# Self-attention's q and k made transposed from stationary weight chunks, with rope on VectorE alone

### What is the reference?

```python
def _apply_rope(x, cos, sin):
    xe, xo = (x[..., 0::2], x[..., 1::2])
    re = xe * cos - xo * sin
    ro = xe * sin + xo * cos
    return jnp.stack([re, ro], axis=-1).reshape(x.shape)
...
q = (hidden_states @ Wq).reshape(b, s, H, D).transpose(0, 2, 1, 3)
k = (hidden_states @ Wk).reshape(b, s, HKV, D).transpose(0, 2, 1, 3)
v = (hidden_states @ Wv).reshape(b, s, HKV, D).transpose(0, 2, 1, 3)
q = _apply_rope(q, cos, sin)
k = _apply_rope(k, cos, sin)
qg = q.reshape(b, HKV, G, s, D)
scores = jnp.einsum('bkgqd,bkpd->bkgqp', qg, k) * scale
scores = jnp.where(causal, scores, jnp.float32(-1e+30))
probs = jax.nn.softmax(scores, axis=-1)
out = jnp.einsum('bkgqp,bkpd->bkgqd', probs, v).reshape(b, H, s, D)
```

### Which lines change?

q and k are no longer made by rows and then transposed: each 128-column chunk of the weights is the stationary operand and the normalised latents are streamed, so that q and k come out with their dimensions on partitions. The weights are reordered on the host so that the even and the odd dimensions of rope lie in separate chunks, and the angles are laid out as dimension by token. The ten transposes, their copies and GpSimd's part of rope go away. VectorE makes both products over all 1280 columns, with cos in slot 16 and with sin in slot 17, and the difference and the sum (640 columns each) in slot 18. ScalarE spreads the rotated keys into `k_diag` with four copies of 32 partitions. A similarity is now made of two matmuls over 64 partitions, for the even and the odd dimensions, accumulated; the matmuls of the two `part`s (partitions 0 to 63 and 64 to 127, each with a PSUM bank of its own) alternate. The tail is changed in the same way, with GpSimd still making its part of rope there.

```diff
-CONSTS = [("ident", 128), ("cos", HEAD_DIM // 2), ("sin", HEAD_DIM // 2), ("mask", TOKENS), ("rank", EXPERTS)]
+CONSTS = [("ident", 128), ("cos", TOKENS), ("sin", TOKENS), ("mask", TOKENS), ("rank", EXPERTS)]
...
-A_FRONT = [(10, "y"), (12, "h1t"), (13, "q0"), (14, "k"), (15, "v"), (18, "tr0"), (19, "tr2"), (20, "s0")]
-B_FRONT = [(13, "q1"), (18, "tr1"), (20, "s1")]
+A_FRONT = [(10, "y"), (12, "h1t"), (13, "q0"), (14, "k"), (15, "v"), (20, "s0")]
+B_FRONT = [(13, "q1"), (20, "s1")]
...
-                        if it.front and i == 15:
-
-                            pool.wait_ge(a_drained, it.a("k"))
-                            even, odd, cos, sin = rotations()
-                            nc.gpsimd.tensor_tensor(rope[2], even, sin, ALU.mult).then_inc(rope_pool_step, 1)
-                            nc.gpsimd.tensor_tensor(rope[3], odd, cos, ALU.mult).then_inc(rope_pool_step, 1)
-                        if it.front and i == 16:
-                            odd = rotations()[1]
-                            pool.wait_ge(rope_pool_step, 2 * r + 2)
-                            pool.wait_ge(rope_dve_step, 2 * r + 1)
-                            nc.gpsimd.tensor_tensor(odd, rope[2], rope[3], ALU.add).then_inc(rope_odd_ready, 1)
...
+                def spread_keys(rows_of):
+
+                    for k in range(KV_HEADS):
+                        on, at = slice(32 * k, 32 * k + 32), TOKENS * (k % 2)
+                        last = nc.scalar.copy(k_diag[on, :, :, at:at + TOKENS],
+                                              rows_of[on, :, :, 4, :])
+                    return last
...
-                        nc.scalar.copy(qk_row[:, 0:512], bank_a[:, :]).then_inc(a_drained, 1)
+                        nc.scalar.copy(qk_by_parity[:, 0, :, 0:4, :], bank_a[:, :].rearrange("p (c b n) -> p b c n", b=2, n=TOKENS)).then_inc(a_drained, 1)
                         act.wait_ge(b_filled, it.b("q1"))
-                        nc.scalar.copy(qk_row[:, 512:1024], bank_b[:, :]).then_inc(b_drained, 1)
+                        nc.scalar.copy(qk_by_parity[:, 1, :, 0:4, :], bank_b[:, :].rearrange("p (c b n) -> p b c n", b=2, n=TOKENS)).then_inc(b_drained, 1)
                     if it.front and i == 15:
                         act.wait_ge(a_filled, it.a("k"))
-                        nc.scalar.copy(qk_row[:, INNER:], bank_a[:, 0:KV_HEADS * HEAD_DIM]).then_inc(a_drained, 1)
+                        nc.scalar.copy(qk_by_parity[:, :, :, 4, :], bank_a[:, 0:256].rearrange("p (two b n) -> p two b n", two=2, b=2)).then_inc(a_drained, 1)
...
-                        by_row = q_t[:, :, :, :].rearrange("p b c n -> p c b n")
-                        act.wait_ge(a_filled, it.a("tr0"))
-                        nc.scalar.copy(by_row[:, 0:4, :, :],
-                                       bank_a[:, :].rearrange("p (c b n) -> p c b n", c=4, b=2)).then_inc(a_drained, 1)
-                        act.wait_ge(b_filled, it.b("tr1"))
-                        nc.scalar.copy(by_row[:, 4:8, :, :],
-                                       bank_b[:, :].rearrange("p (c b n) -> p c b n", c=4, b=2)).then_inc(b_drained, 1)
-                    if it.front and i == 20:
-                        act.wait_ge(a_filled, it.a("tr2"))
-                        for half in range(2):
-                            on = slice(64 * half, 64 * half + 64)
-                            last = nc.scalar.copy(k_diag[on, :, :, on],
-                                                  bank_a[on, 0:256].rearrange("p (k b n) -> p b k n", k=2, b=2))
-                        last.then_inc(a_drained, 1)
+                        act.wait_ge(rope_even_ready, r + 1)
+                        act.wait_ge(rope_odd_ready, r + 1)
+                        spread_keys(qk_by_parity).then_inc(k_diag_ready, 1)
...
-                    if it.front and 16 <= i <= 17:
-
-                        even, odd, cos, sin = rotations()
+                    if it.front and 16 <= i <= 18:
+
+                        even, odd, _, _ = rotations()
+                        both = flat_qk.rearrange("p (c n) -> p c n", n=TOKENS)
+                        by_cos, by_sin = (shared[:, 1280 * k:1280 * k + 1280].rearrange("p (c n) -> p c n", n=TOKENS) for k in range(2))
                         if i == 16:
                             dve.wait_ge(a_drained, it.a("k"))
-                            nc.vector.tensor_tensor(rope[1], odd, sin, ALU.mult).then_inc(rope_dve_step, 1)
+                            nc.vector.tensor_tensor(by_cos, both, const("cos").unsqueeze(1).broadcast_to([128, 20, TOKENS]), ALU.mult).then_inc(rope_dve_step, 1)
+                        elif i == 17:
+                            nc.vector.tensor_tensor(by_sin, both, const("sin").unsqueeze(1).broadcast_to([128, 20, TOKENS]), ALU.mult).then_inc(rope_dve_step, 1)
                         else:
-                            nc.vector.tensor_tensor(rope[0], even, cos, ALU.mult).then_inc(rope_dve_step, 1)
                             dve.wait_ge(rope_dve_step, 2 * r + 2)
-                            dve.wait_ge(rope_pool_step, 2 * r + 2)
-                            nc.vector.tensor_tensor(even, rope[0], rope[1], ALU.subtract).then_inc(rope_even_ready, 1)
+                            nc.vector.tensor_tensor(even, by_cos[:, 0:10, :], by_sin[:, 10:20, :], ALU.subtract).then_inc(rope_even_ready, 1)
+                            nc.vector.tensor_tensor(odd, by_sin[:, 0:10, :], by_cos[:, 10:20, :], ALU.add).then_inc(rope_odd_ready, 1)
...
+                def transposed(ps, w, which):
+
+                    for n, c in enumerate(which):
+                        last = nc.tensor.matmul(ps[:, n * 128:(n + 1) * 128], w[:, c * 128:(c + 1) * 128], h_t[0][:, :], start=True, stop=True)
+                    return last
+
+                def similarities(q, banks, begins, filled):
+
+                    for c in range(2):
+                        for b in range(2):
+                            for two in range(2):
+                                for part in range(2):
+                                    on = slice(64 * part, 64 * part + 64)
+                                    ends = two == 1 if begins else (two == 1 and c == 1 and b == 1)
+                                    last = nc.tensor.matmul(banks[part][:, (2 * c + b) * 128:(2 * c + b + 1) * 128],
+                                                            q[on, two, b, 2 * c:2 * c + 2, :].rearrange("p c n -> p (c n)"),
+                                                            k_diag[on, two, b, :], start=begins and two == 0, stop=ends)
+                                    if c == 1 and b == 1 and two == 1:
+                                        last.then_inc(filled[part], 1)
...
-                        nc.tensor.matmul(bank_a[:, :], h_t[0][:, :], wq[:, 0:512], start=True, stop=True).then_inc(a_filled, 1)
+                        transposed(bank_a, wq, range(0, 4)).then_inc(a_filled, 1)
                         use_b(it, "q1")
-                        nc.tensor.matmul(bank_b[:, :], h_t[0][:, :], wq[:, 512:1024], start=True, stop=True).then_inc(b_filled, 1)
+                        transposed(bank_b, wq, range(4, 8)).then_inc(b_filled, 1)
                     if i == 14:
                         use_a(it, "k")
-                        nc.tensor.matmul(bank_a[:, 0:KV_HEADS * HEAD_DIM], h_t[0][:, :], wk, start=True, stop=True).then_inc(a_filled, 1)
+                        transposed(bank_a, wk, range(0, 2)).then_inc(a_filled, 1)
                     if i == 15:
                         use_a(it, "v")
                         for b in range(2):
                             last = nc.tensor.matmul(bank_a[:, 256 * b:256 * b + 256], h_twice[:, b, :, :].rearrange("p two n -> p (two n)"), wv,
                                                     start=True, stop=True)
                         last.then_inc(a_filled, 1)
-                    if i == 18:
-                        pe.wait_ge(rope_even_ready, r + 1)
-                        pe.wait_ge(rope_odd_ready, r + 1)
-                        for ps, use, filled, name, c0 in ((bank_a, use_a, a_filled, "tr0", 0), (bank_b, use_b, b_filled, "tr1", 4)):
-                            use(it, name)
-                            for c in range(c0, c0 + 4):
-                                last = nc.tensor.transpose(ps[:, (c - c0) * 128:(c - c0 + 1) * 128], qk_row[:, c * 128:(c + 1) * 128], ident)
-                            last.then_inc(filled, 1)
-                    if i == 19:
-                        use_a(it, "tr2")
-                        for c in range(2):
-                            last = nc.tensor.transpose(bank_a[:, c * 128:(c + 1) * 128], qk_row[:, (CHUNKS + c) * 128:(CHUNKS + c + 1) * 128], ident)
-                        last.then_inc(a_filled, 1)
                     if i == 20:
                         use_b(it, "s1")
                         use_a(it, "s0")
-
-                        for part, (ps, filled) in enumerate(((bank_a, a_filled), (bank_b, b_filled))):
```

(131 more changed lines are left out.)

### What did one profiled run look like?

One profiled execution on the slowest core, in us unless ns is written; L12 is line 12 of the kernel. 1 busy time (PEld: TensorE's weight loads), 2 busy tenths in 40 slices (PEclk: granted clock), 3 DMA queues, 4 the chain that ended last, 5 costly groups with the idle time before them and its releaser, 6 DMA issues.

```text
span 1590.3 us, 22932 instructions
## 1 busy us (share of the span) xinstructions
PE 1553.9 (98%) x7926; PEld 1264.5 (80%) x7926; DVE 1366.2 (86%) x2617; ACT 1145.4 (72%) x1482; POOL 730.9 (46%) x708
## 2 busy tenths in 40 slices
PE   7999999999999999999999999999999999999996
PEld 6877788887878878787887878878888788878875
DVE  6888998979889798997979989798897989988784
ACT  5676777777777776777767777777777767777762
POOL 4554633555534554444546434555344545434212
PEclk9999999999999999999999999999999999999997
DMA  3111110011110011110111110111110111000000
GB/s 127 59 38 35 38 35 20 21 36 39 35 40 29 8 39 37 38 35 2 38 37 38 35 39 2 37 38 35 40 35 3 38 37 39 35 11 8 17 1 4
DMA packets 21109, 50.72 MB, mean 32 GB/s; under 512 B 4185, under 2 KB 12674, under 8 KB 20610
## 3 DMA queue, kind: packets, MB, share of 16 engines
q1 hardware_dynamic: 20994, 49.25, 9.4%
HBM read 47.95 MB, written 1.17 MB: 31 GB/s over the span
## 4 chain that ended last, share of the span: by engine, by line
PE 62%; DVE 24%; ACT 8%; issue 5%; DMA 0%; POOL 0%; ACTq 0%; POOLq 0%; DVEq 0%
PE out_ps L1379 22%; PE score_ps L1379 22%; DVE p_lo L982 9%; DVE expo L1249 4%; PE bank_a L1580 4%; ACT p_hi L777 2%; PE bank_b L1455 2%; PE bank_a L1649 2%; DVE xh_lo L1007 2%; DVE xt_lo L1001 1%; PE bank_b L1567 1%; DVE q_lo L1033 1%; ACT L900 1%; ACT L840 1%; DVE att L1210 1%
## 5 line engine op out<-in xcount | busy, mean ns | idle before, releaser
L900 ACT ACTIVATE expo<-score_ps 128x1024 f32<-128x1024 f32 (+1 forms) x416 | 427.8, 1028 | 269.0 <-PE score_ps L1379 266.9
L982 DVE TENSOR_TENSOR p_lo<-expo,p_hi 128x1024 fp32r<-128x1024 f32 (+1 forms) x416 | 543.8, 1307 | 12.5 <-ACT p_hi L777 12.1
L777 ACT CAST p_hi<-expo 128x1024 fp32r<-128x1024 f32 (+1 forms) x416 | 434.2, 1044 | 42.1 <-PE out_ps L1379 20.3
L1249 DVE TENSOR_SCALAR expo<-expo 128x1024 f32<-128x1024 f32 (+1 forms) x416 | 332.7, 800 | 92.1 <-ACT expo L900 91.9
L290 POOL TENSOR_SCALAR ctx<-ctx,neg_mean,rstd 128x127 f32<-128x127 f32 (+1 forms) x416 | 344.1, 840 | 3.7
L1379 PE MATMUL score_ps<-q_hi,xt_hi 128*128 128x512 f32 x830 | 292.9, 434 | 0.0
L1379 PE MATMUL out_ps<-p_hi,xh_hi 128*128 128x512 f32 (+1 forms) x832 | 264.9, 399 | 7.0 <-DVE p_lo L982 4.9
L1379 PE MATMUL score_ps<-q_lo,xt_hi 128*128 128x512 f32 x830 | 259.0, 393 | 0.0
L1379 PE MATMUL out_ps<-p_lo,xh_hi 128*128 128x512 f32 (+1 forms) x832 | 258.2, 391 | 0.0
L1379 PE MATMUL score_ps<-q_hi,xt_lo 128*128 128x512 f32 x830 | 257.8, 392 | 0.0
L1379 PE MATMUL out_ps<-p_hi,xh_lo 128*128 128x512 f32 (+1 forms) x832 | 257.5, 391 | 0.0
(11 more groups left out here) (333 smaller groups left out, 1889.2 us busy)
## 6 DMA issues: line engine op xcount, KB each, us to landing
ctx<-in_ctx SPq DMA_DIRECT2D x32, 768.0 KB
shared<-recip_row SPq DMA_DIRECT2D x30, 512.0 KB, 3.6
kept_sb<-in_kept SPq DMA_DIRECT2D x1, 1412.0 KB, 5.8
shared<-in_project SPq DMA_DIRECT2D x1, 1090.0 KB, 5.1
ctx<-in_ctx SPq DMA_DIRECT2D x32, 32.5 KB
xq<-in_x SPq DMA_DIRECT2D x16, 64.0 KB, 4.3
kept_sb<-in_values SPq DMA_DIRECT2D x1, 1024.0 KB, 9.1
res<-in_x SPq DMA_DIRECT2D x16, 64.0 KB, 3.8
```

Source lines behind the costliest of these rows:

```text
L777: nc.scalar.copy(p_hi[i % P_BUFFERS][0:m, :], e_buffer(parity, i)[0:m, :]).then_inc(p_hi_ready, 1)
L900: nc.scalar.activation(e_buffer(it.parity, i)[0:m, :], score_ps[i % 2][0:m, :], ACT.Exp).then_inc(exp_ready, 1)
L982: nc.vector.tensor_tensor(p_lo[k][0:m, :], e_buffer(parity, i)[0:m, :], p_hi[k][0:m, :].bitcast(f32), ALU.subtract).then_inc(p_lo_ready, 1)
L1249: nc.vector.tensor_scalar(e, e, float(np.exp(-CLIP)), float(np.exp(CLIP)), ALU.max, ALU.min).then_inc(clipped, 1)
```

### How fast was the old version?

| | |
|---|---|
| median of 3 runs | 1589.78 us (1589.63 to 1591.85) |
| the profiled execution | 1592.08 us, span 1590.3 us |
| TensorE busy | 1553.9 us (98%) |
| VectorE busy | 1366.2 us (86%) |
| ScalarE busy | 1145.4 us (72%) |
| GpSimd busy | 730.9 us (46%) |
| mean granted TensorE clock | 0.995 |
| chain that ended last | TensorE 62%, VectorE 24%, ScalarE 8% |

### Did it help?

Slower: a run takes 1.0% more time than it did.

| | before | after |
|---|---|---|
| median | 1589.7 us (1589.35 to 1591.85) | 1606.59 us (1605.75 to 1608.52) |
| profiled span | 1590.3 us | 1606.7 us |
| TensorE busy | 1553.9 us | 1547.5 us |
| VectorE busy | 1366.2 us | 1362.1 us |
| GpSimd busy | 730.9 us | 640.0 us |

The ratio is 1.0104, with a 95% interval of 1.0092 to 1.0115: 1.0% slower, about 17 us. No engine is busier than before, VectorE not even by its total.

The account below looks back on a forecast made before the run. TensorE looked like the bound (98% busy), but VectorE was taken to set slots 16 to 25: +1.0 us a pair over 15 pairs, less the tail, 1590 + 15 - 2 = 1603 us, range 1580 to 1612 us.

Parts of the forecast that it names:

- TensorE looks like the bound, but VectorE sets this stretch: Slots 16 to 25: TensorE is 98% busy, but VectorE is slower, without idle time that matters from 743.9 past 771 us.
- The transposes' time turns into waits: Slots 18 and 19: some 1.4 us a pair of transposes, about 0.3 us of it waiting, becomes TensorE's waits for p_lo.
- TensorE alone would gain 1.4 us a pair: Transposes of slots 18 and 19 gone: TensorE by itself would gain 15 x 1.4 = 21 us.
- the way to the other side: Later slack lets VectorE catch up, TensorE keeps most of its 1.4 us a pair: about 1572 us; faster had chance 0.22.
- VectorE's net 1.3 us: Rope's passes on VectorE take 4.6 for 2.5 us, 2.1 us more; p_lo gives back 0.8 us: net 1.3 us.
- The slack of 0.3 us before it bites: Of VectorE's 1.3 us more, 0.3 us is absorbed by slack, leaving +1.0 us a pair.
- 15 pairs alike: The loop's +1.0 us a pair was taken for all 15 pairs: +15 us.
- The similarities take as long as before: Twice as many matmuls over 64 partitions, halves overlapping: 32 start within 1.8 us, as long as 16 full ones before.
- The tail 1 to 2 us shorter: The tail loses transposes and two copies between rope and the similarities: about -1 us to -2 us.
- ScalarE off the path: ScalarE saves about 1 us a pair, which is off the path.

### Why was the prediction right, and where its terms were off?

A pair of batch elements runs through 26 slots. In each, TensorE makes the scores of one context tile and weighs an earlier one, for which it needs the `p_lo` that VectorE makes. The last pair is the last one with rope in the loop; behind the loop comes the tail, with code of its own. Times of stretches are from the middle of the run if nothing else is said.

The change moved GpSimd's half of rope to VectorE and took ten transposes off TensorE. The cause of the loss is VectorE's extra work in slots 16 to 18, at the head of a stretch (slots 16 to 23) in which VectorE and not TensorE sets the pace: with rope divided between GpSimd and VectorE as before, and all else as changed, the kernel took 1591.5 instead of 1606.6 us. With one VectorE pass of 640 columns taken out (0.74 us from start to start), a pair became 0.74 us shorter; with eight transposes (0.8 us) given back to TensorE, it became 0.02 us longer. The forecast was 1603 us.

**TensorE looks like the bound, but VectorE sets this stretch: right.** The page gives TensorE 98% and VectorE 86% of the span, and names the matmuls first in the chain. But the 14% that VectorE is idle are not in this stretch. Before, from 743.86 to 772.4 us it had no gap, and TensorE waited for `p_lo` in slot 24 (0.26 us). After, VectorE's busy total is lower (1362.1 against 1366.2 us) and the kernel is slower for VectorE's sake all the same.

**The transposes' time turns into waits: right.** The ten transposes had held TensorE's stream for about 1.5 us a pair, waiting included (forecast 1.4 us); they went, and TensorE's waits for `p_lo` rose from 4.9 to 29.4 us in all (1.1 us of this in the first pair, which the change does not touch). Some 0.4 us of the 1.5 us was waiting: in the last pair, where VectorE is not the slower engine and TensorE waits for nothing, the ten took 1.1 us.

**TensorE alone would gain 1.4 us a pair: wrong, about half of it.** In that last pair, from the v projection in slot 15 to the output heads that begin the tail, the time fell by 0.8 us (36.4 to 35.6 us), about what 1.1 us of transposes less 0.4 us that the new similarities cost (below) leave. Over 15 pairs that would be 11 to 12 us and not the 21 us of the forecast, nor the 1572 us named as the way to the other side. It shows also what a pair gains where the transposes are on the path: there, with eight put back, that way took 0.9 us longer, against 0.02 us in the pairs before.

**VectorE's net 1.3 us: right, if a little large.** From start to start it was 1.15 us, and the stretch from slot 16's scores to slot 24's weighing grew by 1.16 us; the forecast's 1.3 us is a sum of durations, in which neighbours overlap. Two passes of 1280 columns at 1.49 us and two of 640 at 0.82 us stand against three of 640. The time that GpSimd gives back was there too. The kernel before, GpSimd's timeline and then VectorE's:

```profile
739.90 2.56 POOL L677 TENSOR_TENSOR shared<-qk,consts_sb 128x640 f32<-128x640 f32 x1
746.56 1.89 POOL L682 TENSOR_TENSOR qk<-shared 128x640 f32<-128x640 f32 x1 [4.11 <-DVE shared L1188]
```

```profile
740.94 2.07 DVE L1249 TENSOR_SCALAR expo<-expo 128x1024 f32<-128x1024 f32 x1
```

GpSimd's sum ended at 748.45 us, and the `p_lo` issued at 747.53 us ended at 749.53 us, 1.1 us behind it: nearly all of its 1.22 us of work came after the sum. The Trainium skill, "SBUF — State Buffer", section "SBUF: two separate sides", says that VectorE and GpSimd share one pair of ports: a GpSimd instruction, or a VectorE instruction with two inputs in SBUF or in a two-port mode, whichever starts first, holds the pair for its whole length. The trace agrees: the `p_lo`, which reads two tiles of SBUF, waited out the sum. The clip at 740.94 us (2.07 instead of 0.69 us) lost its time in the same way to GpSimd's second product, which ended at 742.46 us. Over the run the change took 16.4 us off the `p_lo`s and 18.5 us off the clips. Of these 35 us only the 0.8 us a pair inside the stretch, 12 us, counted; the rest lay in slot 15, behind which VectorE has idle time (1.85 us after, 0.25 us before).

**The slack of 0.3 us before it bites: wrong.** The forecast took 0.3 us off VectorE's 1.3 us a pair for slack. There was none over the whole stretch, since its end was a place where TensorE waited already: the stretch grew by all of VectorE's 1.15 us, and a pair by 1.25 us, not 1.0 us; 0.09 us of this lie outside the stretch and are not explained.

**15 pairs alike: wrong for the last.** It has the rope but no next context for VectorE to prepare, and it became 0.8 us shorter. So the pairs cost 17.5 - 0.8 = 16.7 us instead of 15 us, and the tail gained 2.8 us instead of 2 us. These two errors nearly cancel, which is luck. The larger part of the distance from 1603 to 1606.6 us is the 2.5 us by which the kernel after was later before its first v projection, in work that the change leaves alone.

**The similarities take as long as before: wrong by 0.4 us.** The change makes them of twice as many matmuls over 64 partitions. The two alternating halves do overlap, and pairs start every 0.11 us. The forecast read this from matmuls of the same kind at the start of the run, from the first start to the last, and so left out both ends. But 0.2 us go by behind the first pair and 0.2 us before the next scores: 2.1 against 1.70 us. In the kernel as changed TensorE has to wait anyway, so in all pairs but the last this cost nothing that was seen. It is part of why the kernel without rope came out at 1577.0 us and not at the 1556 to 1568 us expected of it; the other part is a wait of TensorE in slot 24, 0.39 us, that stays, as VectorE has no gap in slots 18 to 23 even without rope.

**The tail 1 to 2 us shorter: right in direction, too small.** From the start of the output heads to the end it went from 44.5 to 41.7 us; with the changed code it took 41.6 to 42.0 us in all five traces. By the second half's exponential 0.5 us of it is gained. The largest single piece, 1.7 us, has nothing to do with rope, and no run isolates why it came: the sixteen matmuls of the last output projection ran at another clock. They took 2.05 us in all five traces with the changed tail; of the old tail there is one trace. Before, then after:

```profile
1576.24 3.78 PE L1687 MATMUL out_ps<-kept_sb,expo 128*128 128x128 f32 x16
```

```profile
1594.30 2.05 PE L1670 MATMUL out_ps<-kept_sb,expo 128*128 128x128 f32 x16
```

**ScalarE off the path: right, but it saved 0.2 us a pair and not 1 us.** It lost two copies of 0.6 us, while spreading the keys grew from two copies of 64 partitions to four of 32. Before, then after:

```profile
755.92 0.74 ACT L884 COPY k_diag<-bank_a 64x256 f32<-64x256 f32 x2
```

```profile
764.34 1.65 ACT L756 COPY k_diag<-qk 32x256 f32<-32x256 f32 x4 [1.80 <-DVE qk L1174]
```

ScalarE now waits 1.80 us for rope's sum there, and the exponential of slot 19 comes behind it. This is not on the path: VectorE has no gap behind it, so it never waits for that exponential.

### What carries over to other kernels?

Where several engines work in lockstep, ask of the stretch in which the change acts which engine has no gap there, and not of the page which is busiest: here 1.95 us more of VectorE's work (from start to start), less 0.8 us of contention given back, lengthened a stretch in which VectorE was full by 1.16 us, and 1.1 us of transposes taken off TensorE in it bought nothing. In the last pair, where VectorE was not full, the same change gained 0.8 us. Before taking work off the engine that looks like the bound, see where in the stretch it already waits, even for 0.3 us: here the waits took up all that was saved. Moving an operation from GpSimd to VectorE gives back what the two cost each other; here only the part that fell where VectorE had no idle time is seen in the length of a pair.

### What did the runs show of the hardware?

- Matmuls over 64 partitions in alternating halves and two banks: pairs every 0.11 us, as fast as one full matmul, with 0.2 us behind the first pair and before the next full matmul. The Trainium skill, "TensorEngine Tiling (Array Packing)", section "Key Properties", says that a change of the tiling mode drains TensorE; the two gaps agree with it.
- The granted clock in the tail fell at other points in the two kernels. Windows of 5 us from 19 to 34 us behind the start of the output heads, before and then after (busy us and count of PE, PEld, DVE, ACT, POOL, then the granted clock):

```profile
1565.00:1570.00 5.00, 2.46 (x19) 1.83 (x17) 4.34 (x11) 3.43 (x7) 1.04 (x1) 0.99 0.00 0
1570.00:1575.00 5.00, 4.81 (x15) 3.55 (x15) 2.02 (x6) 0.78 (x3) 0.00 (x0) 0.50 0.00 0
1575.00:1580.00 5.00, 5.00 (x21) 4.28 (x20) 0.49 (x2) 0.15 (x1) 0.00 (x0) 0.50 0.06 16
```

```profile
1584.00:1589.00 5.00, 2.24 (x13) 2.11 (x14) 4.75 (x12) 3.64 (x7) 1.04 (x1) 0.71 0.00 0
1589.00:1594.00 5.00, 5.00 (x19) 3.57 (x18) 2.06 (x5) 1.12 (x3) 0.00 (x0) 0.60 0.00 0
1594.00:1599.00 5.00, 2.50 (x19) 2.19 (x19) 1.27 (x6) 0.00 (x0) 1.00 (x2) 1.00 0.04 13
```

Before, the clock was at 0.50 behind a window in which TensorE was busy for 2.46 us of 5; after, it fell within such a window (2.24 us) already, and was back at 1.00 when the sixteen matmuls came, which took 2.05 us at that level (2.4 GHz) and 3.78 us at 0.50 (1.2 GHz) before.
